# Moving the first attention head's preparation into the expert blocks of a fused attention and mixture-of-experts kernel

## What was changed

The first head's work moves. `pre_blocks` lays projections, values and max tiles over the last 32 routed blocks (`MIXED`): four projections and four value items in blocks 3 to 15, then one item a block and from block 22 two items a block. Five items are left for after the blocks, where they stand between the last downward products; the first score tiles are issued there as well. The downward products trail by four blocks instead of three. The buffers of head 0 get memory of their own, apart from that of the feed-forward part, and their constants are set at the start. The bound is taken in pieces between blocks: five reductions along the row, a transpose through TensorE, a row maximum, and a product of ones with a diagonal matrix that spreads it; GpSimd's reduction over partitions is gone. The rounding of weighed hidden values (`hid_hi`) goes from VectorE to ScalarE. In all heads the moves of a head's keys and queries are regrouped, 12 transfers where there were 18. The diff's core ("..." marks lines left out; `chunk_scale`, `bound_second` and `bound_third` hold the operations that stood in one piece before):

```diff
-DOWN = 3
+DOWN = 4
 EPS = 1e-5
 SCALE = DH ** -0.5
...
-MOVES_MAX = 4
-MOVES_REST = 6
+MOVES_MAX = (4, 2, 2)
+MOVES_REST = 4
...
-PRE = head_items() + max_items(0) + max_items(1)[:3] + [("turn_max", 0)] + max_items(1)[3:2 * (STEPS - MAX_AT)]
-FIRST = PRE.index(("turn_max", 0)) + 4
+MIXED = 2 * NBR
+PROJ_BLOCK = (3, 6, 10, 13)
+V_BLOCK = (8, 11, 14, 15)
+
+
+def pre_blocks():
+
+    at = [[] for _ in range(MIXED)]
+    for kind, blocks in (("proj", PROJ_BLOCK), ("v", V_BLOCK)):
+        for c, B in enumerate(blocks):
+            at[B].append((kind, c))
+    tiles = [("max", 0, qt, kc) for kc in range(KC) for qt in range(QT)] + max_items(1)[:2 * (STEPS - MAX_AT)]
+    for B in range(NBR, MIXED):
+        room = 1 if B < NBR + 6 else 2
+        while len(at[B]) < room:
+            if B == TURN_BLOCK and ("turn_max", 0) not in at[B]:
+                at[B].append(("turn_max", 0))
+            else:
+                at[B].append(tiles.pop(0))
+    return at, tiles
+
+
+TURN_BLOCK = MIXED - 3
+AT_BLOCK, AFTER = pre_blocks()
+PRE = [it for work in AT_BLOCK for it in work] + AFTER
+MAX0_DONE = max(k for k, it in enumerate(PRE) if it[0] == "max" and it[1] == 0) + 1
+MAX0_BLOCK = max(B for B in range(MIXED) if any(it[0] == "max" and it[1] == 0 for it in AT_BLOCK[B]))
+HEAD_DONE = len(head_items())
+RING = len([it for work in AT_BLOCK[:NBR + 9] for it in work])
+assert RING % 6 == 2
+MOVED = [PRE.index(("proj", c)) + 1 for c in range(4)]
...
         def aux_bank(k):
 
-            return ps_a[:, ring(k) if k >= 4 else k % 2, :]
+            if k < 2:
+                return ps_a[:, 0, :]
+            return ps_a[:, (k - 1) % 2 if k < RING else k % 3, :]
 
         def aux_before(k):
 
-            if k < 7:
-                return k - 1 if k < 4 else k
+            if k < 4:
+                return (0, 1, 0, 2)[k]
+            if k < RING + 3:
+                return k - 1 if k < RING else (0, RING, RING - 1)[k - RING]
             return k - 2
...
                 sp.dma_start(dst[:], src).then_inc(ld_pos, DMA)
+            sp.dma_start(w_in[:], w_head[0]).then_inc(w_loaded, DMA)
             sp.wait_ge(w1_split, 1)
             sp.dma_start(wqkv_sb[:], wqkv_all).then_inc(ld_wqkv, DMA)
-            sp.wait_ge(wmax_ready, 2)
...
-
-            def move(part, first, end, a, chunks):
-
+
+            def move_keys(part, a, chunks):
+
+                first, end = ((0, 2), (2, 3), (3, 4))[part]
                 sp.wait_ge(lo_done, chunks + end)
                 c = slice(first * 512, end * 512)
-                for dst, src, p0 in ((qm1[a][0:DH, c], qk_hi, 0), (qm1[a][DH:P, c], qk_lo, 0),
-                                     (km1[a][0:DH, c], qk_hi, DH), (km1[a][DH:P, c], qk_hi, DH)):
+                for dst, src, p0 in ((km1[a][0:DH, c], qk_hi, DH), (km1[a][DH:P, c], qk_hi, DH)):
                     sp.dma_start(dst, src[p0:p0 + DH, c]).then_inc(moved_max[part], DMA)
-                for dst, src, p0 in ((qm2[a][0:DH, c], qk_hi, 0), (km2[a][0:DH, c], qk_lo, DH)):
-                    sp.dma_start(dst, src[p0:p0 + DH, c]).then_inc(moved_rest, DMA)
+                if part == 0:
+                    for dst, src, p0 in ((qm1[a][0:DH, c], qk_hi, 0), (qm1[a][DH:P, c], qk_lo, 0)):
+                        sp.dma_start(dst, src[p0:p0 + DH, c]).then_inc(moved_max[part], DMA)
+
...
@@ -361,30 +403,27 @@
                         elif it[0] == "proj":
                             swap(it[1], k)
                     if qc == 1 and s == MAX_AT + 1 and not (last and a == 1):
-                        for part, (first, end) in enumerate(((0, 2), (2, 3), (3, 4))):
...
+                            move_keys(part, 1 - a, 4 * (hd + 1) + 8 * g)
+                        move_rest(1 - a)
                 if qc == 1 and not last:
                     sp.wait_ge(w_split, hd + 2 + 2 * g)
                     sp.dma_start(w_in[:], w_head[g * 2 + (hd + 2)]).then_inc(w_loaded, DMA)
                 return k
 
 
-            for c in range(4):
...
-                sp.dma_start(dst, src[p0:p0 + DH, :]).then_inc(moved_max[0], DMA)
-            for dst, src, p0 in ((qm2[0][0:DH, :], qk_hi, 0), (km2[0][0:DH, :], qk_lo, DH)):
-                sp.dma_start(dst, src[p0:p0 + DH, :]).then_inc(moved_rest, DMA)
+            swap(0, MOVED[0])
             sp.wait_ge(w_split, 1)
             sp.dma_start(w_in[:], w_head[1]).then_inc(w_loaded, DMA)
-            k = 0
-            for it in PRE:
-                k += 1
-                if it[0] == "turn_max":
-                    max_row(0, k)
...
             k = unit(0, 0, k, False)
             for g in range(PAIRS - 1):
                 for U in range(1, UNITS + 1):
@@ -413,8 +452,9 @@
 
                 kind = it[0]
                 dst = aux_bank(k)
-                if k >= 2:
-
+                if k in (2, RING):
+                    pe.wait_ge(gate_done, 2 if k == 2 else 3)
+                if aux_before(k) > 0:
                     pe.wait_ge(aux_free, on_dve(aux_before(k)))
...
-                    if t == NQ - 2 and j % 4 == 1:
-                        if j == 1:
-                            pe.wait_ge(gate_done, 2)
-                        aux(PRE[j // 4], j // 4, 0, 0, 0, 0)
...
+                    if t == 0 and j == 8:
+                        pe.wait_ge(gate_done, 1)
+                        pe.wait_ge(bound_ready, 1)
+                        nc.tensor.transpose(ps_a[0:5, 0, 0:P], bound[:, 0:5], eye_sb[:]).then_inc(bound_turned, 1)
+                    if t == 0 and j == 12:
+                        pe.wait_ge(const_ready, 5)
+                        pe.wait_ge(bound_diag, 1)
+                        mm(ps_a[:, 0, P:P + 5], ones[0:5, :], diag[0:5, 0:5], start=True, stop=True).then_inc(bound_spread, 1)
+
+            def mixed_block(B, k):
+
+                t, j = 1 + B // NBR, B % NBR
+                n = t * NBR + (SHARED + NBR + j)
+                work = AT_BLOCK[B]
+                up(t + 1, j, n)
+                if work:
+                    aux(work[0], k, 0, 0, 0, 0)
+                if j < DOWN:
+                    down(t, NBR - DOWN + j, n - DOWN)
+                else:
+                    if j == DOWN:
+                        down_b2(t + 1)
+                    down(t + 1, j - DOWN, n - DOWN)
+                if len(work) > 1:
+                    aux(work[1], k + 1, 0, 0, 0, 0)
+                if j == 6:
+                    turn_gate(t)
+                return k + len(work)
+
+            routed_chunk(0)
+            k = 0
+            for B in range(MIXED):
+                k = mixed_block(B, k)
...
-                        pe.wait_ge(aux_free, len(PRE))
+                        pe.wait_ge(gate_done, 4)
+                        pe.wait_ge(aux_free, HEAD_DONE)
...
-            for k in range(4, len(PRE)):
+            last = SHARED + NQ * NBR
+            for i in range(DOWN):
+                if i >= 2:
+                    pe.wait_ge(sil_ready, last - 3 + i)
+                    pe.wait_ge(hid_ready, NQ * NBR - 3 + i)
+                    scores(i - 2, 1, 0)
+                    scores(i - 2, 0, 0)
                 aux(PRE[k], k, 0, 0, 0, 0)
-                if k == FIRST:
-                    pe.wait_ge(const_ready, 4)
-                if k in (FIRST, FIRST + 3, FIRST + 6):
-                    L = (k - FIRST) // 3
-                    scores(L, 1, 0)
-                    scores(L, 0, 0)
-            k = len(PRE)
+                k += 1
+                down(NQ - 1, NBR - DOWN + i, last - DOWN + i)
+            while k < len(PRE):
+                aux(PRE[k], k, 0, 0, 0, 0)
+                k += 1
+            turn_gate(NQ - 1)
+            scores(2, 1, 0)
+            scores(2, 0, 0)
...
+            def high_weighed(n):
+
+                act.wait_ge(hid_ready, n - SHARED + 1)
+                act.wait_ge(y_done, n - 3)
+                nc.scalar.activation(hid_hi[:, n % 4, :], hid[:, n % 4, :], ACT.Copy).then_inc(high_routed, 1)
...
+            for c in range(NQ):
                 for j in range(NBR):
-                    silu(j, t * NBR + (SHARED + NBR + j))
-                    if j == 4:
-                        silu_gate(t)
-                    if t == NQ - 2 and j in (5, 9, 13):
-                        high_part(j // 4 - 1, 0, True)
-
-            for t in range(NQ - 2):
-                routed_chunk(t)
-            routed_chunk(NQ - 2)
-            high_part(3, 0, True)
+                    n = c * NBR + SHARED + j
+                    silu(j, n)
+                    if n > SHARED:
+                        high_weighed(n - 1)
+                    if c > 0 and j == 4:
+                        silu_gate(c - 1)
+                    B = (c - 2) * NBR + j
+                    if B - 5 in PROJ_BLOCK:
+                        high_part(PROJ_BLOCK.index(B - 5), 0, True)
+                    if B == NBR + 8:
+                        high_weights(1)
+            high_weighed(SHARED + NQ * NBR - 1)
             silu_gate(NQ - 1)
...
-            high_weights(1)
...
```

(216 more changed lines are left out.)

83 lines of the change are left out of this document (11 added, 72 removed).

## The computation

```python
# x: (1, 2048, 128); 16 heads of 64; 64 routed experts of 128 -> 32 -> 128, top 8; 2 shared experts of 256
xn = layernorm(x)
# attention
q, k, v = heads(xn @ w_qkv.T)
fenc = fourier @ w_fproj.T + b_fproj
q = q * cos + rotate_half(q) * sin + fenc
k = k * cos + rotate_half(k) * sin + fenc
s = merge(softmax(q @ k.T / 8) @ v) @ w_out.T + b_out
# feed-forward
tw, ti = top_k(softmax(xn @ router_w + router_b), 8); tw = tw / sum(tw)
routed = sum_e cw[:, e] * (silu(xn @ w1[e] + b1[e]) @ w2[e] + b2[e])     # cw: tw where ti == e, else 0
shared = sum_s (silu(xn @ sw1[s] + sb1[s]) @ sw2[s] + sb2[s])
out = x + s * silu(routed + shared)
```

## The kernel as it stood

| | before |
|---|---|
| median of 3 runs | 1429.05 us (1428.43 to 1429.59) |
| profiled execution | 1426.43 us, span 1424.6 us |
| TensorE busy | 1353.7 us (95%) |
| VectorE busy | 1228.2 us (86%) |
| ScalarE busy | 1165.8 us (82%) |
| GpSimd busy | 1149.8 us (81%) |
| TensorE busy, 60 to 90 us | 20.90 of 30 us, granted clock 0.83 |
| TensorE busy, 160 to 180 us | 20.00 of 20 us, granted clock 1.00 |
| TensorE busy, 180 to 200 us | 14.20 of 20 us, granted clock 0.95 |
| TensorE busy, 200 to 220 us | 12.17 of 20 us, granted clock 0.50 |
| TensorE busy, 220 to 240 us | 16.86 of 20 us, granted clock 0.69 |
| TensorE busy, 240 to 260 us | 20.00 of 20 us, granted clock 1.00 |

### Its profile

How to read it: one execution, slowest core, us unless ns; L and a number is a source line. 1 busy time by engine, 2 the same in 40 slices (tenths; PEclk the granted TensorE clock), 3 DMA queues, 4 the chain that set the end, 5 groups by cost and what they waited for, 6 DMA issues and landing times.

```text
span 1424.6 us, 42091 instructions
## 1 busy us (share of the span) xinstructions
PE 1353.7 (95%) x17456; PEld 890.4 (63%) x17456; DVE 1228.2 (86%) x2199; ACT 1165.8 (82%) x1846; POOL 1149.8 (81%) x1185
## 2 busy tenths in 40 slices
PE   7879968999999999999999999999999999999997
PEld 5658843566666666666666666666666666666665
DVE  6857879989898989898989899988999898989883
ACT  4723414999999998999899989989999889999996
POOL 2657763989798978988898889888989798979866
PEclk7989977999999999999999999999999999999998
DMA  7000020303020302121121212020302030302101
GB/s 252 3 0 1 12 62 13 73 10 71 9 65 12 68 12 57 26 54 27 35 48 32 49 24 59 22 59 17 66 17 64 13 70 10 71 10 65 37 2 32
DMA packets 45519, 57.94 MB, mean 41 GB/s; under 512 B 10576, under 2 KB 29680, under 8 KB 44528
## 3 DMA queue, kind: packets, MB, share of 16 engines
q1 hardware_dynamic: 45328, 55.25, 16.4%
HBM read 12.09 MB, written 1.05 MB: 9 GB/s over the span
## 4 chain that ended last, share of the span: by engine, by line
PE 57%; ACT 12%; DVE 11%; POOL 9%; issue 5%; SPq 3%; DMA 3%; POOLq 0%; ACTq 0%; DVEq 0%
PE ps_s L593 10%; PE ps_s L594 9%; PE ps_a L429 9%; PE ps_o L620 5%; PE ps_o L619 5%; PE ps_o L617 5%; ACT ph L752 5%; POOL pl L1151 4%; DVE max_p L917 3%; ACT pf L760 3%; ACT ps_s L763 3%; PE ps_a L452 2%; POOL turn L1131 2%; SPq L331 2%; POOL swapped L1129 2%
## 5 line engine op out<-in xcount | busy, mean ns | idle before, releaser
L1151 POOL TENSOR_TENSOR pl<-pf,ph 128x512 f16<-128x512 f32 x640 | 731.1, 1159 | 140.8 <-ACT pf L760 137.0
L917 DVE TENSOR_REDUCE max_p<-ps_a 128x1 f32<-128x512 f32 x1024 | 688.1, 683 | 97.4 <-PE ps_a L429 85.0
L752 ACT ACTIVATE ph<-ps_s 128x1024 f16<-128x1024 f32 x512 | 530.2, 1035 | 99.9 <-PE ps_s L594 95.4
L619 PE MATMUL ps_o<-v,ph 128*128 128x64 f16 x4096 | 447.3, 193 | 0.0
L617 PE MATMUL ps_o<-v,ph 128*128 128x65 f16 x4096 | 446.7, 192 | 0.2 <-ACT o_raw L775 0.2
L620 PE MATMUL ps_o<-v,pl 128*128 128x65 f16 x4096 | 445.9, 192 | 0.0
L617 PEld LDWEIGHTS ps_o<-v,ph 128*128 128x128 f16 x4096 | 379.9, 96 | 63.9 <-ACT o_raw L775 0.6
L619 PEld LDWEIGHTS ps_o<-v,ph 128*128 128x128 f16 x4096 | 375.8, 96 | 68.9
L429 PE MATMUL ps_a<-km,qm 128*128 128x512 f16 x1024 | 392.8, 385 | 11.4 <-DMA km<-qk_hi 11.3
L593 PE MATMUL ps_s<-qm,km 128*128 128x512 f16 x1024 | 388.0, 379 | 11.6 <-DVE pl L1017 9.9
L594 PE MATMUL ps_s<-qm,km 66*128 66x512 f16 x1024 | 389.7, 381 | 0.0
(11 more groups left out here) (155 smaller groups left out, 1467.0 us busy)
## 6 DMA issues: line engine op xcount, KB each, us to landing
swapped<-turn SPq DMA_DIRECT2D x256, 64.0 KB, 2.1
qm<-qk_hi SPq DMA_DIRECT2D x30, 128.0 KB, 2.4
km<-qk_hi SPq DMA_DIRECT2D x30, 128.0 KB, 2.4
qm<-qk_hi SPq DMA_DIRECT2D x60, 64.0 KB, 2.0
km<-qk_hi SPq DMA_DIRECT2D x60, 64.0 KB, 2.0
w_sb<-w SPq DMA_DIRECT2D x2, 1280.0 KB, 7.2
qm<-qk_lo SPq DMA_DIRECT2D x15, 128.0 KB, 2.4
km<-qk_lo SPq DMA_DIRECT2D x15, 128.0 KB, 2.4
```

The source lines that it names most:

```text
L619: mm(dst[:, 0:DH], ph[:, L % 4, c], v_sb[a][:, kt, VW - DH:VW], start=False, stop=False, skip_group_check=True)
L752: nc.scalar.activation(ph[:, L % 4, :].rearrange("p (i q) -> p i q", i=2), ps_s[:, L % 2, :, :], ACT.Exp, scale=SCALE)\
L917: V.tensor_reduce(max_p[:, U % 2, qt, kc:kc + 1], src, AX.X, ALU.max).then_inc(aux_free, 1)
L1151: G.tensor_tensor(pl[:, L % 4, c], pf[:, n % PF, :], ph[:, L % 4, c], ALU.subtract).then_inc(pl_pool, 1)
```

## A guess before measuring

TensorE, busy for nearly the whole attention loop, was taken as the limit, with its waits and half clock before it as removable. Savings of 16, 0.5, 21.6 net and 1 us sum to 39: 1390 us, between 1378 and 1402.

## Timing with the edit

Faster: a run takes 2.2% less time than it did.

The changed kernel takes 1396.59 us (median of 4 runs, 1394.19 to 1398.34) against 1428.74 us before (4 runs, 1427.74 to 1429.59): a ratio of 0.9775 with the interval 0.9761 to 0.9789, 32 us faster. The profiled execution took 1395.65 us, its span is 1393.9 us, 30.7 us less.

What follows compares the result with a forecast made beforehand.

Steps and rivals of the forecast that it cites:

- The bound: Before the attention loop: removing two TensorE waits, about 8 and 3.1 us, and half clock behind each saves 16 us together.
- That the pieces fit on VectorE: Between routed blocks: the pieces of the bound fit, as VectorE has 3.8 us in 20 idle and gives up the rounding.
- The early reductions of the weights: Routing chain: reductions of 3.35 us and one more leave it; 0.5 us saved, as TensorE has shared blocks to do meanwhile.
- The gap before the loop: Last routed block's spreading product to first product with v: 44.6 us become 12 plus 2 for the clock, saving 30.6 us.
- What the last 32 blocks pay for the work they take in: Last 32 routed blocks: tiles cost 6 us, values 2 us, late VectorE or ScalarE 1 us, set against the head's saving.
- The tiles' part: Last 32 routed blocks: 26 tiles taken in cost 6 us, with products at 0.227 us each.
- The forecast's strongest way to a slower kernel: Full blocks: VectorE and ScalarE stall TensorE, its clock halves, about 50 us more, 1440 us; slower overall had chance 0.02.
- The loop: Attention loop: changes little; fewer moves per head may save 1 us.

## Afterwards

### Why the kernel became faster, and by less than forecast

The main cause, as measured: TensorE stood still, or ran at the lower clock after standing still, at two places ahead of the attention loop, around the bound and between the last routed block and the loop, and the change takes away most of both. Between equal marks of the two traces the first 32 routed blocks shortened from 70.2 to 54.6 us, and the way from the last routed block to the first product with v from 44.6 to 15.2 us, while the last 32 blocks, which took the work in, grew by 10.7 us. With 3.0 us lost in the loop and 0.6 us at the start that makes 30.7 us of span; the medians say 1428.74 to 1396.59 us.

**The bound, forecast at 16 us for two waits of TensorE and the low clock behind each: right, 15.6.** In the kernel before, GpSimd held the low halves of the routed blocks back until 75.7 us. TensorE's wait and GpSimd's timeline there:

```profile
77.03 0.80 PE L407 MATMUL ps_y<-hid_hi,w_hi 128*128 128x512 f32 x1 [7.59 <-POOL hid_lo L1092]
```

```profile
61.70 1.27 POOL L1092 TENSOR_TENSOR hid_lo<-hid,hid_hi 128x512 fp32r<-128x512 f32 x1 [0.45 <-ACT hid_hi L711]
68.56 0.50 POOL L1101 PARTITION_ALL_REDUCE bound<-bound  x1 [5.59 <-issue]
75.73 4.95 POOL L1092 TENSOR_TENSOR hid_lo<-hid,hid_hi 128x512 fp32r<-128x512 f32 x4 [6.66 <-issue]
```

Around a reduction of four columns GpSimd did nothing else for 12.8 us, of which its own record is 0.50. The first routed block's high half was ready at 65.8 us, so for 9.9 of the 12.8 us work was held back; TensorE waited 7.59 us, until the next low half was done. Its second wait, 3.08 us up to 106.89 us, was for a weighing that stood behind VectorE's chain of small operations and the splitting of weights. Behind either wait it ran its products at 0.43 us apiece instead of 0.23 for another 5 to 6 us. GpSimd's waits before and behind the reduction carry no releaser, so the trace does not say what they are. The Trainium skill, GPSIMD Engine Reference (Instruction dispatch), has the first call to a freshly loaded kernel pay a code load of approximately 6 us; that would fit one of the two waits, and no run here separates it. In the changed kernel TensorE is busy 32.5 of the 34 us from 60 to 94 at full clock, where it was busy 24.9 at 0.85. The bound in pieces gives 13.9 of the 15.6 us by itself, on the kernel before; with only the rounding put back on VectorE in the changed kernel, these 32 blocks took 1.7 us more.

**That the pieces fit on VectorE, which was to give up the rounding as well: right, but only together with that.** With the bound in pieces alone, on the kernel before, the gain was about 8 us, as the later blocks gave 4.2 of the 13.9 us back; with everything changed but the rounding put back on VectorE, the kernel took 1403.59 us, 7.0 us more than the changed one. VectorE was then busy 30.3 of 34 us in the first case and 8.83 of 9 us in the second. The rounding's move closes no gap of its own; it makes the room for the rest.

**The early reductions of the weights taken out of the routing, forecast at 0.5 us: 1.4 us less** between the last router product and the first routed block, 33.3 us before and 31.9 after. The reductions by themselves did not bring it: the run with the bound alone, which moved them too, shows 33.6 us there. The four variants of the changed kernel have 31.8 to 32.5 us. Which of their other differences counts, the downward products that trail by four blocks among them, was not run apart.

**The gap before the loop, forecast to shrink by 30.6 us: 29.4.** With the 31 items of tiles put back behind the blocks and all else changed, the gap was 28.9 us and the blocks 6.4 us shorter. So the tiles are worth 13.7 us in the gap and cost 6.4 us in the blocks. The other 15.7 us came with all the rest that changed there, and 14.0 of them lie ahead of the row of maxima, where the kernel before waited for the last projection's swap, the gate and, for 6.93 us, a move of the keys to land. The early values, the early moves and the order of the last products were not separated.

**What the last 32 blocks pay for the work they take in, forecast at 9 us: 10.7.** The tiles' part was put at 6 us and measured 6.4. The forecast's strongest way to a slower kernel, that VectorE and ScalarE stall TensorE in the full blocks and its clock falls, did not happen: the last seven full blocks, of seven products and two tiles or one tile and a turn, follow each other within 1.99 to 2.11 us, with VectorE busy 8.09 of 9 us and the granted clock at 1.00; of the full blocks ahead of them two took 2.98 and 2.61 us. The waits that there are, 4.4 us in the 20 us from 140 (by what ended them: 2.1 and 1.5 VectorE's weighing and rotation, 0.5 a move, 0.3 a value item), lie where rotations, low parts and gates meet. Two projections put two blocks later took 3.3 us out of there and gave 3.0 us back where the first tile then waited for its moves, at 1396.64 us in all.

**The loop, forecast to gain 1 us: it lost 3.0. This step failed.** It was read as unchanged but for fewer transfers. Three things are in it. First, the constants of the second head's buffers, which were filled in the old gap, now stand in GpSimd's queue in the loop's second unit; the third unit (512 queries of a head) took 21.1 us instead of 18.9, and GpSimd's share of the chain that ended last went from 9 to 15% of the span. With these two fills, 1.80 and 0.17 us, put into GpSimd's wait behind the last block it took 18.6 us, in the one run that was made. Second, one late unit took 18.91 instead of 17.70 us; among the seven kernels traced it took 17.7 us twice and 18.9 or 19.0 five times, also where only the bound was changed and the loop left as before, and the cause is open. Third, the regrouped moves took their waits away and it brought next to nothing. The waits of TensorE in the loop, before and then after (who waited for whom, us in total, times, longest):

```profile
PE ps_a L429 <- DMA km<-qk_hi: 7.6, 8, 1.3
...
PE ps_a L433 <- POOL max_h L1140: 0.7, 2, 0.5
```

```profile
PE ps_a L473 <- POOL max_h L1229: 9.5, 8, 1.8
```

The 7.6 us of waits for moved keys are gone, and waits for the split maxima have come, 9.5 us where there were 0.7, one as often as the other, eight times; outside the two units above the loop is 0.4 us shorter.

**The start, which the forecast left out.** In the profiled run the last router product came 2.0 us later than before, with the same products ahead of it; five further traces have it between 29.4 and 32.1 us. A sum over single traces carries that error, which the forecast's range did not name.

Together: 0.4 us on the bound, 1.2 on the gap, 1.7 on the blocks, 4.0 on the loop and 2.0 at the start, less 0.9 on the early reductions, are the 8.4 us between the sum of 39.1 and the measured span. The forecast of 1390 us, 1378 to 1402, held the time, with the loop's step wrong. Not run apart were the trailing by four blocks, the order of the last products and the regrouped moves, so what each of them is worth is not shown.

### What to carry to other kernels

Price a wait of TensorE with the low clock behind it, and look for idle time around an operation whose own record is short: GpSimd did nothing else for 12.8 us around 0.50 us of reduction. Work moved out of a gap is paid at the pace of the engine it fills up, so free that engine first, and see what else the gap had held for nothing: fills of 2 us that cost nothing there cost 2.2 to 2.4 us in a loop where GpSimd sets the pace. Removing a wait in a loop in which four engines are 82 to 96% busy over the span can show no more than the next one, as it did here.

### What the runs showed of the hardware

Some tiny VectorE operations take as long as the GpSimd operation that is under way, and others do not. VectorE's timeline in the changed kernel, and GpSimd's in the same stretch:

```profile
116.10 0.15 DVE L1067 TENSOR_SCALAR wmax<-wmax 128x1 uint32<-128x1 uint32 x1
116.28 0.16 DVE L1068 RECIPROCAL wmax<-wmax 128x1 f32<-128x1 f32 x1
...
117.14 1.22 DVE L1071 TENSOR_SCALAR bound<-bound 128x2 f32<-128x2 f32 x1
...
118.79 1.19 DVE L1074 TENSOR_TENSOR bound<-bound 128x1 f32<-128x1 f32 x1
...
121.53 0.16 DVE L1082 TENSOR_TENSOR rope_scale<-rope_scale,wmax 128x1 f32<-128x1 f32 x1
```

```profile
115.42 1.28 POOL L1202 TENSOR_TENSOR hid_lo<-hid,hid_hi 128x512 fp32r<-128x512 f32 x1 [0.84 <-ACT hid_hi L802]
117.04 1.29 POOL L1202 TENSOR_TENSOR hid_lo<-hid,hid_hi 128x512 fp32r<-128x512 f32 x1 [0.34 <-ACT hid_hi L802]
118.68 1.29 POOL L1202 TENSOR_TENSOR hid_lo<-hid,hid_hi 128x512 fp32r<-128x512 f32 x1 [0.35 <-ACT hid_hi L802]
121.64 1.30 POOL L1202 TENSOR_TENSOR hid_lo<-hid,hid_hi 128x512 fp32r<-128x512 f32 x1 [1.67 <-ACT hid_hi L802]
```

Two operations on one or two columns last 1.19 and 1.22 us, and end at 119.98 and 118.36 us, within 0.03 us of the ends of GpSimd's operations (119.97, 118.33); a like product of one column that starts while GpSimd is idle takes 0.16 us. But the one-column scalar operation and the reciprocal at 116.10 and 116.28 us, with a GpSimd operation under way from 115.42 to 116.70, take 0.15 and 0.16 us. The Trainium skill, SBUF — State Buffer (SBUF: two separate sides), has a pair of ports that GpSimd shares with those VectorE operations that run in a 2-port mode or have two inputs in SBUF; whichever starts first holds the pair under an exclusive lock for the whole instruction, and the other blocks. These rows agree: the product with two inputs waits, the one-column operations with one input do not; which mode the two-column operation ran in, the trace does not say. So in a chain of small operations on VectorE beside a busy GpSimd, a product of two SBUF tiles or an operation on two columns can cost 1.2 us instead of 0.16 to 0.17, and the one-column links with one input cost nothing extra.
